# State-space stage: another schedule for projections and output, gated outputs in another buffer, another ring order

### What is the reference?

```python
def _mamba(x, in_w, conv_w, conv_b, xproj_w, dt_w, dt_b, A_log, D, out_w):
    xz = jnp.einsum('bld,ed->ble', x, in_w)
    u, z = jnp.split(xz, 2, axis=-1)                  # 512 channels each
    u = jax.nn.silu(causal_conv4(u, conv_w) + conv_b) # depthwise, 4 taps
    x_dbl = jnp.einsum('bld,ed->ble', u, xproj_w)     # 16 + 16 + 16
    dt = jax.nn.softplus(x_dbl[..., :16] @ dt_w.T + dt_b)
    Bm, Cm = x_dbl[..., 16:32], x_dbl[..., 32:]
    dA = jnp.exp(dt[..., None] * -jnp.exp(A_log))
    dBu = dt[..., None] * Bm[:, :, None, :] * u[..., None]
    # scan over the tokens: h = dA_t * h + dBu_t ; y = sum over n of h * C_t
    y = (ys + u * D) * jax.nn.silu(z)
    return jnp.einsum('bld,ed->ble', y, out_w)
```

### What was edited?

The small work is put beside other steps: u of the next chunk is projected at steps 0 to 6 of TensorE, the four convolutions at 8 to 19 with the z projections between them, x_proj at 27, then the two halves of the output projection of the chunk before (28, 30), then dt, softplus and dt*u, each 5 to 9 steps earlier than before. The last chunk of a sequence has tables of its own (`OWN3`, `FIN3`, `FRONT0`). The gate multiplies into `dtu`, the buffer of dt*u, and no longer into `u`, and the output projection reads it there, with the waits that follow. The ring is used in the order of six through the first three chunks, and in a written-out order in the fourth.

```diff
--- before.py
+++ after.py
@@ -1197,7 +1197,7 @@
 GN = IC * GB
 M = GN * QN
 XD = DR + 2 * NS
-SLOTS = [g % 6 for g in range(24)] + [g % 5 for g in range(10)] + [g % 6 for g in range(30)]
+SLOTS = [g % 6 for g in range(48)] + [int(slot) for slot in "0213405234012345"]
 
 
 def state_space(nc, sem, io, y, moe, x3):
@@ -1249,38 +1249,45 @@
 
         at = lambda *steps: dict(zip(steps, range(len(steps))))
         each = lambda name, *steps: {m: [(name, c)] for m, c in at(*steps).items()}
-        FIN = {"vector": {8: [("gate", 3)], **each("add", 22, 25)},
-               "tensor": each("out", 19, 21)}
-        OWN = {"tensor": each("z", 4, 6, 9, 11),
-               "scalar": {**each("z", 9, 10, 13, 14), 16: [("zsilu",)]},
-               "vector": {24 + 16 * k: [("gate", k)] for k in range(3)}}
-        NORM = {"vector": {27: [("out_stat",)]}, "gpsimd": {32: [("out_stat",)]},
+        FIN = {"vector": {10: [("gate", 3)], **each("add", 31, 33)},
+               "tensor": each("out", 28, 30)}
+        FIN3 = {"vector": {10: [("gate", 3)], **each("add", 41, 43)},
+                "tensor": each("out", 38, 40)}
+        OWN = {"tensor": each("z", 10, 14, 17, 21),
+               "scalar": {**each("z", 13, 17, 20, 24), 27: [("zsilu",)]},
+               "vector": {30: [("gate", 0)], 42: [("gate", 1)], 58: [("gate", 2)]}}
+        OWN3 = {"tensor": each("z", 7, 9, 13, 14),
+                "scalar": {**each("z", 12, 13, 15, 16), 18: [("zsilu",)]},
+                "vector": {26: [("gate", 0)], 42: [("gate", 1)], 58: [("gate", 2)]}}
+        NORM = {"vector": {35: [("out_stat",)]}, "gpsimd": {39: [("out_stat",)]},
                 "scalar": {54 + i: [("out_norm", i)] for i in range(TT)},
                 "sync": {63: [("out_norm",)]}}
-        PREP2 = {"sync": {29: [("y_load",)]}, "vector": {38: [("in_stat", 0)]}, "gpsimd": {39: [("in_stat", 0)]},
+        PREP2 = {"sync": {35: [("y_load",)]}, "vector": {42: [("in_stat", 0)]}, "gpsimd": {43: [("in_stat", 0)]},
                  "scalar": each("in_norm0", *range(54, 54 + TT))}
         PREP3 = {"vector": {1: [("in_stat", 1)]}, "gpsimd": {1: [("in_stat", 1)]},
-                 "tensor": each("xnT", 12, 13, 14, 15),
-                 "scalar": {**{m: [("in_norm1", c) for c in cs] for m, cs in {5: (0, 1), 6: (2, 3), 7: (4, 5), 8: (6, 7)}.items()},
-                            **each("xnT", 15, 17, 18, 19)}}
-        CHAIN = {"sync": {39: [("bc",)], **{50 + 4 * c: [("dt_out", c)] for c in range(3)}, 62: [("dt_out", 3)],
-                          55: [("dt_in", 0)], 61: [("du_in", 0)]},
-                 "tensor": {**each("conv", 23, 25, 27, 29), 36: [("xproj",)], **each("dt", 40, 41, 43, 45)},
-                 "scalar": {**each("conv", 26, 28, 30, 32), 33: [("silu",)], 38: [("xproj",)], 39: [("halo",)],
-                            **each("dt", 43, 44, 46, 48), 49: [("softplus", 0)], 51: [("softplus", 1)]},
-                 "gpsimd": {48 + 4 * c: [("dtu", c)] for c in range(IC)}}
-        FRONT = {**CHAIN, "tensor": {**each("u", 12, 14, 16, 18), **CHAIN["tensor"]},
-                 "scalar": {**each("u", 15, 17, 19, 21), **CHAIN["scalar"]}}
-        FRONT0 = {**CHAIN, "tensor": {**each("u", 16, 17, 18, 20), **CHAIN["tensor"]},
-                  "scalar": {**each("u", 20, 21, 22, 23), **CHAIN["scalar"]}}
-        WEIGHTS = {"sync": {32: [("weights",)]}}
+                 "tensor": each("xnT", 15, 16, 17, 18),
+                 "scalar": {**{m: [("in_norm1", c) for c in cs] for m, cs in {5: (0, 1), 7: (2, 3), 9: (4, 5), 11: (6, 7)}.items()},
+                            **each("xnT", 17, 18, 19, 20)}}
+        FRONT = {"sync": {31: [("bc",)], **each("dt_out", 48, 52, 56, 60), 50: [("dt_in", 0)], 53: [("du_in", 0)]},
+                 "tensor": {**each("u", 0, 2, 4, 6), **each("conv", 8, 12, 15, 19), 27: [("xproj",)],
+                            **each("dt", 33, 34, 36, 38)},
+                 "scalar": {**each("u", 3, 5, 7, 9), **each("conv", 11, 15, 18, 22), 23: [("silu",)], 30: [("xproj",)],
+                            31: [("halo",)], **each("dt", 36, 37, 39, 41), 42: [("softplus", 0)], 44: [("softplus", 1)]},
+                 "gpsimd": each("dtu", 43, 47, 51, 55)}
+        FRONT0 = {"sync": {41: [("bc",)], **each("dt_out", 57, 60, 62, 63), 58: [("dt_in", 0)], 61: [("du_in", 0)]},
+                  "tensor": {**each("u", 19, 20, 22, 23), **each("conv", 24, 26, 28, 31), 37: [("xproj",)],
+                             **each("dt", 43, 44, 46, 48)},
+                  "scalar": {**each("u", 21, 22, 24, 26), **each("conv", 27, 29, 31, 33), 34: [("silu",)], 40: [("xproj",)],
+                             41: [("halo",)], **each("dt", 46, 47, 49, 51), 52: [("softplus", 0)], 54: [("softplus", 1)]},
+                  "gpsimd": each("dtu", 53, 57, 60, 63)}
+        WEIGHTS = {"sync": {34: [("weights",)]}}
 
         def beside(who, b, s, m):
 
             first, last = isinstance(b, int) and b == 0, isinstance(b, int) and b == NB - 1
             before = (b, s - 1) if s else None if first else (b - 1, QB - 1)
             after = (b, s + 1) if s < QB - 1 else None if last else (b + 1, 0)
-            for table, where in ((FIN, before), (OWN, (b, s)), (NORM, None if s or first else (b - 1, None)),
+            for table, where in ((FIN3 if s == QB - 1 else FIN, before), (OWN3 if s == QB - 1 else OWN, (b, s)), (NORM, None if s or first else (b - 1, None)),
                                  (WEIGHTS, (b, s)),
                                  (PREP2, (b + 1, None) if s == 2 and not last else None),
                                  (PREP3, (b + 1, None) if s == 3 and not last else None),
@@ -1354,18 +1361,22 @@
 
         def local_slot(op, s):
 
-            kind = op[0]
+            kind, c = op[0], op[1] if len(op) > 1 else 0
             if kind == "xnT":
-                return op[1]
+                return c
             if kind == "z":
-                return CHUNK_SLOTS * (s + 1) + op[1]
-            return CHUNK_SLOTS * s + 4 + {"u": 0, "conv": 4, "xproj": 8, "dt": 9}[kind] + (op[1] if len(op) > 1 else 0)
+                return CHUNK_SLOTS * (s + 1) + (c if s == QB - 1 else 5 + 2 * c)
+            if kind == "conv" and s:
+                return CHUNK_SLOTS * s + 4 + 2 * c
+            if kind == "u" and s:
+                return CHUNK_SLOTS * s + c
+            return CHUNK_SLOTS * s + {"u": 4, "conv": 8, "xproj": 12, "dt": 13}[kind] + c
 
         def out_slot(b, s):
 
             if isinstance(b, int) and b == NB - 1 and s >= QB - 2:
                 return BATCH_SLOTS * b, BATCH_SLOTS
-            local = BATCH_SLOTS + local_slot(("conv", 0), 1) if s == QB - 1 else local_slot(("conv", 0), s + 2)
+            local = BATCH_SLOTS + local_slot(("dt", 0), 1) if s == QB - 1 else local_slot(("dt", 0), s + 2)
             return BATCH_SLOTS * b, local + (4 if s == QB - 2 else 0)
 
         def slot_of(op, b, s):
@@ -1643,10 +1654,12 @@
                         act.wait_ge(S["halo_ok"], q + 2)
                     elif kind == "u":
                         need(act, dt_out[op[1]], 16 * q)
+                        need(act, S["dtu_ok"], IC * (q - 1) + op[1] + 1)
                         nc.scalar.copy(upad[:, op[1], TAPS - 1:], R).then_inc(S["a_free"], 1)
                     elif kind == "conv":
                         c = op[1]
-                        need(act, S["o_full"], 2 * (q - 1))
+                        need(act, S["sum_ok"], GN // 2 * (q - 1))
+                        need(act, S["dtu_ok"], IC * (q - 1))
                         nc.scalar.activation(u[:, p, c], R, ACT.Identity, bias=cb[:, d, c:c + 1]).then_inc(S["a_free"], 1)
                     elif kind == "z":
                         need(act, S["gate_ok"], IC * q)
@@ -1667,7 +1680,7 @@
                     elif kind == "dt":
 
                         c = op[1]
-                        need(act, S["bu_ok"], product(b, s - 1, 0))
+                        need(act, S["o_full"], 2 * (q - 1))
                         need(act, du_out[c], 16 * (q - 1))
                         nc.scalar.activation(dtu[:, p, c], R, ACT.Abs, bias=dtb[:, d, c:c + 1])
                         nc.scalar.activation(dt[:, c], R, ACT.Relu, bias=dtb[:, d, c:c + 1]).then_inc(S["a_free"], 1)
@@ -1741,8 +1754,9 @@
                     elif kind == "gate":
                         k = op[1]
                         dve.wait_ge(S["z_ok"], q + 1)
+                        dve.wait_ge(du_out[k], 16 * q + 16)
                         dve.wait_ge(S["sum_ok"], GN // 2 * q + 2 * k + 2)
-                        y = u[:, p, k] if d == 0 else u[:, p, k, ::-1]
+                        y = dtu[:, p, k] if d == 0 else dtu[:, p, k, ::-1]
                         nc.vector.tensor_tensor(y, ps_y[:, :], sz[:, k], ALU.mult).then_inc(S["gate_ok"], 1)
                     elif kind == "add":
                         j = op[1]
@@ -1828,8 +1842,6 @@
                         c = op[1]
                         if c == 0:
```

(6 more changed lines are left out.)

### What did one profiled run look like?

How to read it: one execution, slowest core, us unless ns; L and a number is a source line. 1 busy time by engine, 2 the same in 40 slices (tenths; PEclk the granted TensorE clock), 3 DMA queues, 4 the chain that set the end, 5 groups by cost and what they waited for, 6 DMA issues and landing times. The chain is left out here.

```text
span 8311.1 us, 93030 instructions
## 1 busy us (share of the span) xinstructions
PE 6520.0 (78%) x25353; PEld 3068.8 (37%) x25353; DVE 5161.9 (62%) x6712; ACT 3369.8 (41%) x5974; POOL 4274.6 (51%) x2638
## 2 busy tenths in 40 slices
PE   7889999877777577777777777777678687669997
PEld 3444444434455322222222222222223222446665
DVE  6666666636411178887888878888888888431113
ACT  2334444442000155555555555556555555211111
POOL 3221222200122277787877778777877788223333
PEclk8999999988778788888888888888888788679999
DMA  4222233313234333333333333332333233222224
GB/s 89 60 54 52 60 63 63 58 52 99 73 91 100 84 86 86 72 88 78 94 78 76 81 84 90 90 75 73 93 75 98 65 89 75 93 57 47 56 58 107
DMA packets 416599, 636.78 MB, mean 77 GB/s; under 512 B 62534, under 2 KB 227718, under 8 KB 413766
## 3 DMA queue, kind: packets, MB, share of 16 engines
q1 hardware_dynamic: 377110, 569.68, 27.7%
q0 software_dynamic: 38960, 60.97, 4.0%
HBM read 489.85 MB, written 147.10 MB: 77 GB/s over the span
## 5 line engine op out<-in xcount | busy, mean ns | idle before, releaser
L1540 POOL TENSOR_TENSOR ss_h<-ss_h,ss_C 128x1024 f32<-128x1024 f32 x1024 | 2404.0, 2369 | 602.4 <-ACT ss_hs L1605 252.1
L1594 ACT ACTIVATE ss_ps_e<-ss_dtr,ss_A 128x512 f32<-128x512 f32 x2048 | 1375.0, 688 | 831.2 <-DVE ss_h L1721 523.9
L1721 DVE TENSOR_TENSOR_SCAN ss_h<-ss_ps_e,ss_hs,ss_h 128x512 f32<-128x512 f32 x1024 | 1250.8, 1269 | 266.7 <-ACT ss_ps_e L1594 264.6
L1721 DVE TENSOR_TENSOR_SCAN ss_h<-ss_ps_e,ss_h 128x512 f32<-128x512 f32 x1024 | 1186.2, 1206 | 283.5 <-ACT ss_ps_e L1594 282.0
L403 ACT ACTIVATE at_pt<-at_psT 128x512 f32<-128x512 f32 (+3 forms) x1536 | 711.8, 490 | 1063.0 <-PE at_psT L575 798.4
L1774 PE MATMUL ss_ps_r<-ss_dtu,ss_rep 128*128 128x512 f32 x768 | 537.2, 788 | 750.1 <-DVE ss_h L1706 540.8
L1788 PE MATMUL ss_ps_y<-ss_h,ss_sel 128*32 128x512 f32 x4096 | 993.1, 627 | 12.7 <-POOL ss_h L1540 12.4
L1706 DVE TENSOR_TENSOR ss_h<-ss_ps_r,ss_B 128x2048 f32<-128x2048 f32 x384 | 871.0, 2268 | 133.2 <-PE ss_ps_r L1774 68.0
L457 DVE TENSOR_REDUCE at_mx<-at_ring 128x1 f32<-128x512 f32 (+3 forms) x1536 | 783.7, 552 | 210.4 <-PE at_ring L548 128.7
L1548 POOL TENSOR_TENSOR ss_h<-ss_dur,ss_B 128x1024 f32<-128x1024 f32 x256 | 598.1, 2359 | 241.7 <-PE ss_ps_y L1788 235.8
L545 PE MATMUL at_ring<-at_Ks,at_Qs 96*128 96x512 bf16 (+3 forms) x1536 | 516.6, 351 | 62.9 <-DVE at_mx L457 52.4
(11 more groups left out here) (240 smaller groups left out, 9184.3 us busy)
## 6 DMA issues: line engine op xcount, KB each, us to landing
ss_dtr<-ss_scr_dt SPq DMA_DIRECT2D x512, 256.0 KB, 4.8
ss_B<-ss_scr SPq DMA_DIRECT2D x128, 256.0 KB, 5.0
ss_scr_dt<-ss_upad SPq DMA_DIRECT2D x128, 256.0 KB, 2.0
ss_dur<-ss_scr_du SPq DMA_DIRECT2D x512, 64.0 KB
ss_C<-ss_scr SPq DMA_DIRECT2D x256, 128.0 KB, 6.0
at_scr<-at_parts SPq DMA_DIRECT2D x32, 768.0 KB, 3.9
at_Qs<-at_scr SPq DMA_DIRECT2D x192, 128.0 KB, 4.8
at_Ks<-at_scr SPq DMA_DIRECT2D x192, 128.0 KB, 7.0
```

What stands on the lines that cost most here:

```text
L1540: nc.gpsimd.tensor_tensor(x, x, C4[:, 2 * half:2 * half + 2], ALU.mult).then_inc(S["g_ok"], 1)
L1594: nc.scalar.activation(ps_e[:, m % E], dtr[:, k % 2, G % GB], ACT.Exp, scale=A[:, d, G, n:n + 1]).then_inc(S["exp_ok"], 1)
L1721: nc.vector.tensor_tensor_scan(x, ps_e[:, m % E], x, hs[:, G, n:n + 1] if s % CH else 0.0, ALU.mult, ALU.add).then_inc(S["h_ok"], 1)
```

### How fast was the old version?

| what | value |
|---|---|
| time, median of 3 runs | 8306.56 us (8283.45 to 8352.67) |
| profiled execution's own time / span | 8312.88 us / 8311.1 us |
| granted TensorE clock, whole span | 0.856 |
| first scan of the state-space stage starts | 2947.4 us |
| last scan starts | 7121.7 us |
| 4000 to 7100 us (3100 us): VectorE busy | 2554.37 us |
| same: ScalarE busy | 1725.14 us |
| same: GpSimd busy | 2468.53 us |
| same: TensorE matmul busy | 2327.83 us, clock 0.84 |

### Did it help?

The edit cost 2.7% of the run time.

The kernel after takes 8533.05 us (median; 8498.77 to 8550.06), the kernel before 8295.01 us beside it: ratio 1.0268, 95% interval 1.0206 to 1.0331. It became 238 us slower, where 8040 us was forecast.

A forecast was written before the change was run, and what follows sets the result against it. VectorE was taken to bound the state-space stage, only its idle time winnable: 7.5 + 2.5 - 1.5 = 8.5 us a chunk, times 32 = 272 us, so 8307 - 272 = 8035 us; predicted 8040 us, between 7920 and 8190.

The forecast's parts named there:

- VectorE's wait for exps: State-space stage: VectorE waits for ScalarE's exps, 399.5 us or 16.8 us a chunk; 7.5 us a chunk was to go.
- the wait of a gate: VectorE's wait at the last gate, 3.0 us a chunk (70.5 us): two steps later hides most, 2.5 us won.
- the adds: VectorE's adds after the output projection: second half right after a sum over states, three steps not four, 1.5 us a chunk lost.
- the ring: Waits for a free ring buffer, 2.1 us a chunk (48.9 us): leave second and third chunks, fourth reuses tightly, nothing net.
- VectorE bounds the stage: State-space stage: VectorE works 2554 of 3100 us, untouched; only its 546 us idle, about 23 us a chunk, can be won.
- The earlier dt: Chunk heads: dt leaves 5 steps earlier for three chunks of four; heads cost VectorE 3 to 6 us; fourth head stays.
- convolutions spread over the chunk meet an engine that keeps up: ScalarE stands behind convolutions 346.9 us; spreading them was to help take 7.5 us a chunk off the wait for exps.
- the last gate: The gate said to cause the 70.5 us wait; two steps later, about 2.4 us, hides most of 3.0 us a chunk.
- counter-scenario: Strongest way to a slower kernel: output projection waits and ring reuse add 192 + 160 us against gates' 80, near 8580 us.
- tight reuse of the ring: In the slower case: ring buffers reused tightly, some 5 us four times a sequence, 160 us added.

### Why was the prediction wrong?

The forecast was a gain of 8.5 us in each of 32 chunks: 7.5 us off VectorE's wait for exps, 2.5 us off the wait of a gate (VectorE's product of a summed tile and silu(z)), 1.5 us lost before the adds (which take up the output projection), nothing for the ring. Ratios below are to the kernel before, measured beside each kernel.

**What held.** VectorE bounds the stage, and only its idle time could change: its work stayed, its idle time in 3100 us went from 546 to 693 us. The earlier dt removed the wait at the chunk's head: ScalarE's wait for that load fell from 213.8 to 9.5 us, and VectorE's idle time before the first scan of a chunk, 2.5 to 6.7 us, went to none. It went at the head of a sequence's first chunk too, which the prediction took to stay as it is. The ring order was taken as neutral; with the old order put back the kernel took 8559.24 us against 8533.05, so it cost nothing.

**The step that failed.** The prediction said that convolutions spread over the chunk meet an engine that keeps up, and took 7.5 us a chunk off the wait for exps. No row was given for that, and what stands in front of a convolution in TensorE's queue was not looked at. The wait for exps rose by about 6.4 us a chunk instead (399.5 us in 23.8 chunks to 523.1 us in 22.5). Since TensorE's queue runs in order, a convolution put beside step 12 starts only after the spread of step 12 (the matmuls that spread dt*u over the partitions), and that only after VectorE's multiply: TensorE was idle for 3.22 us with the convolution's input ready, then needed 7.4 us for both, ScalarE waited 8.36 us at the eviction, and four exps in hand did not cover it.

**The main cause, shown.** Work that was ready stood in TensorE's queue behind a spread that waited for VectorE. With the second convolution alone, in three chunks of four, issued a step earlier, ahead of the spread, the kernel took 8367.51 us: ratio 1.0076 in place of 1.0268, about 159 us less. With six more projections also moved one step earlier it took 8334.08 us (1.0050), which the noise does not tell from the one convolution; with the output projection alone two and one steps earlier 8420.29 us (1.0144); with all of these 8250.01 us (0.9939), 0.6% faster than the kernel before. No work was taken out and no wait was dropped; only the order of TensorE's queue changed. TensorE's idle time before the spreads even stayed: 689.4 us in 3000 us with the one convolution earlier, 728.1 in 3100 without. It is not that wait that costs, but what stands behind it. In the words of the Trainium skill, the page "TensorE: Matmul & The Clock Gate", section "Step-by-step: what each phase is for", loads of weights may be pulled ahead but "the MATMULs themselves stay in program order"; the traces agree, since the convolution that was ready stood still for the 3.22 us.

**What this does not cover.** The 159 us are not two thirds of the 238, as the run repairs only the first three chunks of a sequence. In the profiled executions these lost some 115 us together by the change, and with the convolution earlier they take about 40 us less than in the kernel before. The other half of the loss is in the last chunk, and stays.

**A term with the right size and the wrong step: luck.** The gates are no longer waited for: 70.5 us to none, 3.0 us a chunk where 2.5 were forecast. But the prediction named the wrong gate. It put the 70.5 us down to the last gate (step 8, now 10), which was never waited for in that stretch; all 23 waits stood before the first gate, at step 24, as here in the kernel before, between the two adds (L1759):

```profile
5095.56 0.66 DVE L1759 TENSOR_TENSOR ss_x<-ss_x,ss_ps_a 128x512 f32<-128x512 f32 x1
5100.97 0.69 DVE L1746 TENSOR_TENSOR ss_u<-ss_ps_y,ss_sz 128x512 f32<-128x512 f32 x1 [2.50 <-PE ss_ps_y L1788]
5102.71 0.66 DVE L1759 TENSOR_TENSOR ss_x<-ss_x,ss_ps_a 128x512 f32<-128x512 f32 x1
```

The change moves that gate too, to step 30 (26 in the last chunk), and the output projection away from the sum it waits for. Already with the output projection one step later in the kernel before, its second half behind that sum, the gate's wait fell from 68.0 to 5.4 us in 3000 us.

**A term with the right sign and the wrong size.** The adds were to lose 1.5 us a chunk, with the second half of the projection behind a sum. They lost about 4.3 us (17.9 us in 23.8 chunks to 112.7 us in 22.5), both halves being late; with them earlier, 103 us came back. The first half was not counted: it stood behind the spread of step 28, for which TensorE had idled 8.00 us. The prediction's counter-scenario did name 3 us for each of two adds, which is what happened (3.4 and 2.9 us in the first chunk), and came to 8580 us. Its other term, tight reuse of the ring, did not happen, and the wait for exps, which did, was not in it. The prediction gave 3% to a kernel slower by over 1%.

**The sum.** Forecast per chunk: exps -7.5, gates -2.5, adds +1.5, ring 0, together -8.5 us. Read from the waits: +6.4, -3.0, +4.3, +0.5, together about +8.2 us, times 32 = 262 us; measured 238.

**Argued, not tested: the last chunk.** It has tables of its own and went from 143.2 to 157.0 us, about 110 us over eight sequences; it keeps 154.7 us with all of the moves above and 155.9 us with the old ring order. The trace of the kernel after shows the same picture there, with z projections at steps 13 and 14 behind the spread of step 12:

```profile
5049.82 2.08 PE L1788 MATMUL ss_ps_r<-ss_dtu,ss_rep 128*128 128x512 f32 x2 [15.03 <-DVE ss_h L1719]
5051.69 3.62 PE L1839 MATMUL ss_ps_a<-ss_xnT,ss_inwz 128*128 128x512 f32 x4
5055.34 0.58 ACT L1666 COPY ss_sz<-ss_ps_a 128x512 f32<-128x512 f32 x1 [7.20 <-PE ss_ps_a L1839]
5056.55 1.28 DVE L1734 TENSOR_TENSOR_SCAN ss_h<-ss_ps_e,ss_hs,ss_h 128x512 f32<-128x512 f32 x1 [3.25 <-ACT ss_ps_e L1605]
```

VectorE is idle for 10.6 us before scans 16 to 19 there, against 1.4 us in the kernel before, which is most of the 13.8 us. No run moved these projections, so for this half of the loss the cause stays open. In the same chunk the preparation of the next sequence is later than before, not earlier (dt by three steps), which no run put back either.

### What carries over to other kernels?

In a queue that runs in order, look up for every piece of work which wait stands in front of it, and put work whose inputs are ready ahead of a wait, not behind it; distance to the consumer in steps says little. The sign to look for is idle time of the engine directly before a synchronising instruction, followed at once by work that someone else already waits for. Much idle time alone is no sign: it stayed when the loss was mended. Where the engine has no idle time in the stretch, the order may hardly matter: moving the output projection by one step in the kernel before, its second half behind a sum over states, gave a ratio of 1.0008.

### What was not expected of the hardware?

A wait can slow the work behind it. In the kernel after, this is the stretch around the second convolution (start:end, us, PE, PEld, DVE, ACT, POOL busy, clock, DMA share, GB/s):

```profile
5191.70:5193.50 1.80, 1.80 (x5) 0.49 (x3) 0.34 (x2) 1.54 (x3) 0.76 (x1) 1.00 1.08 223
5193.50:5196.70 3.20, 0.00 (x0) 0.00 (x0) 3.20 (x3) 2.24 (x6) 3.20 (x2) 0.82 0.29 63
5196.70:5198.60 1.90, 1.88 (x3) 0.85 (x4) 1.90 (x2) 0.00 (x0) 1.90 (x2) 0.50 0.97 249
5198.60:5203.90 5.30, 5.30 (x9) 2.24 (x8) 1.42 (x2) 0.00 (x0) 5.30 (x3) 0.64 0.55 107
5203.90:5208.40 4.50, 4.50 (x19) 1.03 (x17) 2.99 (x2) 1.99 (x4) 4.50 (x3) 1.00 0.00 0
```

TensorE did nothing for 3.20 us, the granted clock went from 1.00 (2.4 GHz) to 0.50 (1.2 GHz), and came back during the convolution. Of the four convolutions of a chunk only this one was hit: counted from the trace by their order, it took 4.84 to 5.19 us on average (sequences 1 to 7) in three chunks of four, every other one 3.6 or 3.7 us; in the kernel with it one step earlier, in the same place, all took 3.6 or 3.7 us. That is 1.2 to 1.6 us for each of 24 or so chunks, roughly 35 us; the busy times of the convolutions over the whole span say the same (492.7 us after, 458.2 us before). The Trainium skill, page "TensorE: Matmul & The Clock Gate", section "What's actually happening", says that the throttled state is the default and activity releases it; these rows agree. So the order cost twice: the late start, and slow matmuls after the wait, on a piece that was already late. The first half of the output projection had it too: 5.46 us behind the wait of 8.00 us, against 3.7 us for the second half in that chunk.
